# Normalisations at the seams done in the stage ahead, four expert chunks per turn, output products in halves, and the experts' router among the first tiles' scores

## The chip, the cores and the metric

The kernel runs on one core of a Trainium2 chip. The metric is the device time of one execution in microseconds (us), the median of three runs. All times inside the execution are microseconds from the start of the profiled span. PE is the matrix engine, PEld its weight loads, DVE the vector engine, ACT the scalar engine, POOL the GpSimd engine, SP the engine whose queue issues most transfers.

## The reference, cut to what matters

The input has four batches of 512 tokens with 256 features (4 tiles of 128 tokens each). Every batch goes through two sublayers. The weights are shared.

```
# 1. memory attention: 8 heads, 256 memory rows, three steps
Q = layernorm(layernorm_plain(x)) @ Wq.T
for _ in range(3):
    w  = entmax15((xi @ K.T) * beta)      # a root tau per row: sum(max(s - tau, 0)^2) = 1
    xi = w @ V
x = x + concat(xi) @ Wo.T
# 2. transformer block on y = layernorm_plain(x)
h  = rmsnorm(y, ln1);  q, k, v = h @ wq, h @ wk, h @ wv   # 16 heads of 128, causal
y  = y + softmax(q k^T / sqrt(128), causal) v @ wo
t  = rmsnorm(y, ln2)
cw = top-6-of-16 softmax(t @ gate.T), renormalised        # the router
x  = x + y + sum_e cw_e * down_e(silu(t gate_e) * (t up_e)) + shared expert
```

## The kernel before

**Stages.** The program is a setup, the memory attention of batch 0 (the "first stage", names with `_False`), the causal attention of batch 0 (`_first`), and a loop that runs three times: the memory attention of the next batch with the experts of the batch before woven into it (names with `_True` or `_beside`), then that batch's causal attention (`_rest`). Last comes `experts_alone` for batch 3 (`_alone`). Each stage is a block of its own, and the engines meet at its end.

**A turn.** `memory_attention` has six turns: three steps times two pairs of tiles. In a turn DVE, ACT and POOL find the root `tau` for one pair in four evaluations, while PE makes the scores or the output products of the `other` pair. One evaluation k is: ACT and POOL write `r = max(R - tau, 0)` (`sweep`), DVE takes their sums (`sums`, 8 instructions of 512 elements for the pair) and computes a new `tau` in a chain of small instructions (`update`: `newton` for k = 0 and 1, `hermite` for k = 2 and 3). Every update ends in the row L1009, `tau`. Scores come in halves of a tile (`scores(t, s, half)`, 16 matmul records). DVE takes their `maxima`, and ACT copies them to `R` (`save_scores`), which frees their two banks. Before the next step `final` applies the last `tau`, PE transposes (`transpose_r`), and ACT squares into `wT` (`save_weights`). After the third step `project` multiplies with `fold_O`, and DVE adds to `x_all` (L1093, `output`).

**Chunks.** The experts are cut in 25 chunks. A chunk is `up(n)` on PE (12 matmuls of 512 columns, L399, gate half first, then up half), `silu` on ACT (L417), `weigh` on POOL from chunk 3 on (L382), `hide` on DVE (L425), `down(n)` on PE (L409). Gate and up halves have one bank each, so `up(n)` waits for `silu(n - 1)` and, at its middle, for `hide(n - 1)`. With `SLOTS = 5` the turns 0 to 4 hold five chunks each and turn 5 holds none. The order on each engine is written out by hand: each engine runs its instructions in program order.

**Loads.** SP issues the chunk weights `wgu` into three buffers. In `Experts.sync` its order is: chunks 0 to 2, then `store_weights` (it waits for `cwT`, the transposed router weights, stores them to DRAM and waits for that), then the rows `cwB` for `weigh`, then chunk 3 and on, each after the `up` that frees its buffer.

**Router.** `normalise_tokens`, `transpose_tokens`, `keep_tokens`, `products`, `select`, `exponentials` (an Exp on ACT), `normalise`, `transpose` and `keep_transposed` (writes `cwT`) all lie ahead of turn 0. In `experts_alone` they stand in part between the first chunks.

**Seams.** At the start of a memory attention DVE normalises the tokens (L949), PE transposes them (L810) and ACT copies them (`hT_m`). At the start of a causal attention DVE computes statistics (L1382), an inverse root (`inverse_root`: 3 instructions and 4 rounds of 3, each waiting for the one before), `hn` (L1398), PE transposes (L1215), ACT copies to `hT` (L1313), and the first head's q and k products follow (L1235 with `hT_rest`).

## Time and profile before

| what | value |
|---|---|
| median of three runs | 2277.61 us (2275.75 to 2278.07) |
| the profiled execution's own time | 2277.09 us |
| its span | 2275.3 us |
| PE busy / PEld busy | 1940.4 us (85%) / 1552.6 us (68%) |
| DVE busy | 1368.2 us (60%) |
| ACT busy / POOL busy | 1042.7 us (46%) / 676.6 us (30%) |
| mean granted PE clock | 0.94 |

Busy shares are averages over stages with different limits. One pass of the loop lasts about 529 us, and the three passes repeat one another.

### The profile page before, as it was taken

To read this page: it belongs to the slowest core of one execution; us is meant where nothing else is said; L and a number is where in the kernel's file an instruction comes from. 1 tells how busy PE (TensorE), PEld (TensorE's weight loads), DVE (VectorE), ACT (ScalarE), POOL (GpSimd) and SP (SyncE) were. 2 spreads that over 40 slices of the span, in tenths; PEclk is the share of its full clock that TensorE was granted. 3 is DMA by queue.
4 is the path that set the end of the run, shared out by engine and by line. 5 is a ranking of instruction groups with operands and counts; after the bars stand their busy time and mean duration, and the time that the engine had idled before them with its cause. 6 is when DMAs were issued, how large, how long until landed. Compare 5 with 4: busy or idle time off the path is not lost. (4 is left out here: it accounts for less than half of the span.)

```text
span 2275.3 us, 32819 instructions
## 1 busy us (share of the span) xinstructions
PE 1940.4 (85%) x9330; PEld 1552.6 (68%) x9330; DVE 1368.2 (60%) x3720; ACT 1042.7 (46%) x2461; POOL 676.6 (30%) x1040
## 2 busy tenths in 40 slices
PE   5664579998899978998899978999899887999898
PEld 4553466777677765776777766777677765776777
DVE  4799945442888855441888873442688884444211
ACT  1475624442565543441556552443355653444111
POOL 0345413330243312430233431332033330342022
PEclk9878689999999989999999988999999997999899
DMA  2222211101233202110232301110122301110164
GB/s 95 90 87 99 73 41 45 35 28 36 77 109 99 75 10 79 35 35 12 77 102 98 105 13 65 41 35 7 65 93 98 114 27 62 40 35 21 40 203 158
DMA packets 75828, 151.08 MB, mean 66 GB/s; under 512 B 9328, under 2 KB 36720, under 8 KB 75696
## 3 DMA queue, kind: packets, MB, share of 16 engines
q1 hardware_dynamic: 65328, 139.04, 18.6%
q10 hardware_dynamic: 10368, 10.49, 1.4%
q8 instruction: 58, 0.95, 0.2%
q14 instruction: 74, 0.61, 0.1%
HBM read 134.16 MB, written 15.34 MB: 66 GB/s over the span
## 5 line engine op out<-in xcount | busy, mean ns | idle before, releaser
L722 POOL TENSOR_SCALAR r_True<-R_True,tau_True 128x256 f32<-128x256 f32 x432 | 197.6, 476 | 324.1 <-DVE tau_True L1009 324.1
L399 PE MATMUL bank<-tT_hi,wgu 128*128 128x512 f32 x800 | 286.1, 418 | 6.1 <-DMA wgu<-wgu_split 4.5
L982 DVE BATCH_NORM_STATS2 bn_True<-r_True 128x6 f32<-128x512 f32 x432 | 271.6, 693 | 10.9 <-ACT r_True L871 10.1
L382 POOL TENSOR_TENSOR act_g<-act_g,cwB 128x512 f32<-128x512 f32 x88 | 111.9, 1272 | 459.2 <-ACT act_g L417 459.2
L1194 POOL TENSOR_SCALAR prob_rest<-prob_rest,rinv_rest 128x128 f32<-128x128 f32 x192 | 135.8, 724 | 321.8 <-DVE rinv_rest L1361 321.8
L871 ACT ACTIVATE r_True<-R_True,neg_tau_True 128x256 f32<-128x256 f32 x432 | 180.0, 501 | 105.3 <-DVE tau_True L1009 105.3
L760 PE MATMUL bank<-fold_G,wT_True 128*128 128x256 f32 x768 | 174.8, 381 | 17.0 <-ACT R_True L860 17.0
L409 PE MATMUL bank<-wd,hidden 128*128 128x256 f32 x800 | 186.9, 379 | 1.2 <-DVE hidden L425 1.2
L399 PEld LDWEIGHTS bank<-tT_hi,wgu 128*128 128x128 f32 x800 | 152.5, 191 | 42.9 <-DMA wgu<-wgu_split 4.9
L760 PEld LDWEIGHTS bank<-fold_G,wT_True 128*128 128x128 f32 x768 | 144.7, 190 | 42.9 <-ACT R_True L860 22.2
L409 PEld LDWEIGHTS bank<-wd,hidden 128*128 128x128 f32 x800 | 151.9, 190 | 22.9 <-issue 1.6
L860 ACT ACTIVATE R_True<-bank,one_less_max_True 128x256 f32<-128x256 f32 x288 | 112.8, 478 | 118.2 <-DVE one_less_max_True L962 118.2
L399 PE MATMUL bank<-tT_lo,wgu 128*128 128x512 f32 x400 | 159.1, 398 | 0.0
L782 PE MATMUL bank<-ident,R_True 128*128 128x128 f32 x576 | 90.0, 304 | 69.5 <-ACT wT_True L887 51.3
L425 DVE TENSOR_TENSOR hidden<-act_g,bank 128x512 f32<-128x512 f32 x100 | 68.3, 683 | 129.5 <-POOL act_g L382 122.4
L417 ACT ACTIVATE act_g<-bank 128x512 f32<-128x512 f32 x100 | 59.8, 598 | 176.2 <-PE bank L399 176.2
L782 PEld LDWEIGHTS bank<-ident,R_True 128*128 128x128 f32 x576 | 72.3, 155 | 87.3 <-ACT R_True L881 38.6
L1359 DVE TENSOR_REDUCE nmax_rest<-bank 128x1 f32<-128x128 f32 x192 | 94.1, 491 | 59.9 <-PE bank L1252 59.9
L1336 ACT ACTIVATE prob_rest<-bank,nmax_rest 128x128 f32<-128x128 f32 x192 | 101.3, 528 | 59.0 <-DVE nmax_rest L1359 59.0
L1250 PE MATMUL bank<-kT_rest,qT_rest 128*128 128x512 f32 (+3 forms) x384 | 128.0, 455 | 0.0
L1354 DVE COPY v_rest<-bank 128x512 f32<-128x512 f32 x48 | 33.2, 692 | 157.3 <-PE bank L1241 157.3
L956 DVE TENSOR_REDUCE mx_True<-bank 128x2 f32<-128x512 f32 x144 | 98.1, 683 | 38.4 <-PE bank L760 38.4
(302 smaller groups left out, 4073.9 us busy)
## 6 DMA issues: line engine op xcount, KB each, us to landing
wgu<-wgu_split SPq DMA_DIRECT2D x100, 512.0 KB, 3.4
wqkv_rest<-in_wqkv SPq DMA_DIRECT2D x48, 384.0 KB, 3.1
wgu_split<-parts SPq DMA_DIRECT2D x25, 512.0 KB, 2.8
wd<-in_wd SPq DMA_DIRECT2D x100, 128.0 KB, 3.5
cwB<-cw_dram SPq DMA_DIRECT2D x32, 256.0 KB, 4.0
whole<-in_wgu SPq DMA_DIRECT2D x25, 256.0 KB, 3.3
wqkv_first<-in_wqkv SPq DMA_DIRECT2D x16, 384.0 KB, 3.0
wo_rest<-in_wo ACTq DMA_DIRECT2D x3, 2048.0 KB, 10.7
```

The source lines that it names most:

```text
L382: pool.tensor_tensor(self.act_g[:, n % 2, :], self.act_g[:, n % 2, :], self.cwB[:, n % BUFS, :], ALU.mult).then_inc(m.weighted_ready, 1)
L399: last = pe.matmul(self.ps[bank[which]][:, :], self.wgu[:, n % BUFS, w, which, c, :], t[:, c, :], start=(i == 0), stop=(i == len(terms) - 1))
L409: last = pe.matmul(self.ps[4 + t // 2][:, (t % 2) * D:(t % 2 + 1) * D], self.hidden[:, n % 2, t * P:(t + 1) * P], self.wd[:, n % BUFS, :], ...
L722: last = pool.tensor_scalar(r[:, i, j, e, :], R[:, pair[i], j, e, :], BIG, tau[:, i, 2 * j + e:2 * j + e + 1], ALU.min, ALU.max)
L760: last = pe.matmul(bank[:, at:at + MN], lhsT, rhs, start=(c == 0), stop=(c == NC - 1))
L782: last = pe.transpose(bank[:, at + c * P:at + (c + 1) * P], R[:, t, u // 2, u % 2, c * P:(c + 1) * P], ident[:, :])
L860: last = act.activation(R[:, t, u // 2, u % 2, :], ps[score_bank(s, t, u)][:, (u % 2) * MN:(u % 2 + 1) * MN], ACT.Relu, bias=one_less_max[ ...
L871: last = act.activation(r[:, i, j, e, :], R[:, pair[i], j, e, :], ACT.Relu, bias=neg_tau[:, pair[i], 2 * j + e:2 * j + e + 1])
L982: dve.bn_stats(bn[:, k % 2, i, j, :], r[:, i, j, :, :].rearrange("p e n -> p n e")).then_inc(m.stats_done, 1)
L1194: pool.tensor_scalar(prob[:, t, 0:w], prob[:, t, 0:w], rinv[:, t:t + 1], 1.0, ALU.mult, ALU.mult).then_inc(m.prob_ready, 1)
L1250: pe.matmul(ps[t][:, 0:(t + 1) * P], qT[:, t * P:(t + 1) * P], kT[:, 0:(t + 1) * P], start=True, stop=False)
L1336: act.activation(prob[:, t, 0:w], ps[t][:, 0:w], ACT.Exp, bias=nmax[:, t:t + 1], accum_out=rowsum[:, t:t + 1]).then_inc(m.exp_done, 1)
```

## The change

- `SLOTS` goes from 5 to 4: every one of the six turns holds four chunks, and chunk 24 (`LAST`) stands in the end of the last turn. Each engine's order in the turns is written anew. `project` is called for half of the heads, and one tile's product moves from the last turn to behind it.
- `inverse_root` has three rounds in place of four. `hermite` is written with fewer instructions (`SMALL_OPS`: 54 to 49 for a turn).
- The first normalisation of the next stage is made at the end of the stage ahead: token inputs (`normalise_inputs`, `transpose_inputs`, `keep_inputs`) in the setup and around the last causal head, `normalise_states` with its transposes and copies in the tail of the memory attention, three of the four tiles of `normalise_y` at the end of the causal attention, and the fourth (`last_rows`) in the next stage. The first head's weights come in `first_w`, loaded a stage earlier.
- The router's `select`, `exponentials`, `normalise`, `transpose` and `keep_transposed` move from ahead of turn 0 into it.
- The difference of `tT` and its rounded part moves from DVE to POOL, the rounding of `hT` from DVE to ACT. In the causal attention the output product of tile 0 for 15 heads is put ahead of the last head's transposes.

Names of lines in the second kernel differ. The core of the diff (in the turns, `at` is the turn's first chunk):

```diff
-SLOTS = 5
-SMALL_OPS = 54
+SLOTS = 4
+SMALL_OPS = 49
 BIG = 3e38
...
-    for _ in range(4):
+    for _ in range(3):
...
+def load_first(sp, m, io, b):
+
+    if isinstance(b, int) and b == B:
+        return
+    sp.wait_ge(m.qkv_done, b * (3 * H) + 6)
+    sp.dma_start(m.first_w[:, :, :, :], io["wqkv"][0]).then_inc(m.first_w_in, 16)
...
+def normalise_states(dve, m, x_all, b, lo, hi, steps):
+
+    dve.wait_ge(m.x_ready, b * TB + hi)
+    dve.nop(nofuse=True)
...
+    inverse_root(dve, m.root[:, lo:hi, :], m.arg[:, lo:hi, :], m.half[:, lo:hi, :], m.term[:, lo:hi, :], m.lead_step, steps, b)
+    for t in range(lo, hi):
+        dve.tensor_scalar(m.xn[:, t, :], x_all[:, place(b) * TB + t, :], m.mv[:, t, 0:1], m.root[:, t, 1:2],
+                          ALU.subtract, ALU.mult).then_inc(m.hn_ready, 1)
...
         router.load_gate(sp)
+        load_first(sp, m, self.io, b + 1)
...
-            def project(t):
-                pe.wait_ge(m.wT_ready, b * (NS * 4) + (4 * nth(STEPS - 1, t - t % 2 + 1) + 4))
...
+            def project(t, heads):
+                if heads[0] == 0 and t < 2:
+                    pe.wait_ge(m.R_ready, b * (NS * 4) + (NS * 4 + 2))
+                elif heads[0] == 0:
+                    pe.wait_ge(m.x_ready, b * TB + (t - 1))
+                for u in heads:
+                    if u % 2 == 0:
+                        pe.wait_ge(m.wT_ready, b * (NS * 4) + (4 * nth(STEPS - 1, t) + u // 2 + 1))
                     for c in range(NC):
...
                     last_s = s - 1 if pair == PAIRS[0] else s
-                    if last_s >= 0:
+                    if last_s < 0:
+                        scores(other[0], coming, 0)
+                        up(at)
+                        up(at + 1)
+                        scores(other[0], coming, 1)
+                        down(at)
+                        scores(other[1], coming, 0)
+                        up(at + 2)
+                        down(at + 1)
+                        down(at + 2)
+                        if beside:
+                            router.transpose(pe, ident)
+                        up(at + 3)
+                        scores(other[1], coming, 1)
+                    elif coming < STEPS:
+                        up(at)
+                        down(at - 1)
                         transpose_r(other[0], last_s)
-                    up(slot(s, pair, 0))
-                    if coming < STEPS:
                         scores(other[0], coming, 0)
-                    down(slot(s, pair, 0) - 1)
-                    if last_s >= 0:
+                        up(at + 1)
+                        down(at)
                         transpose_r(other[1], last_s)
-                    up(slot(s, pair, 1))
-                    for k in range(1, EVALS):
-                        if coming < STEPS:
-                            scores(other[k // 2], coming, k % 2)
-                        elif k < 3:
-                            project(other[k - 1])
-                        down(slot(s, pair, k) - 1)
-                        if k < EVALS - 1:
-                            up(slot(s, pair, k + 1))
-                    down(slot(s, pair, EVALS) - 1)
-                    up(slot(s, pair, EVALS))
-            if beside:
-                down(STEPS * 2 * SLOTS - 1)
-            for t in PAIRS[1]:
-                transpose_r(t, STEPS - 1)
-            for t in PAIRS[1]:
-                project(t)
+                        scores(other[0], coming, 1)
+                        down(at + 1)
+                        up(at + 2)
+                        scores(other[1], coming, 0)
+                        up(at + 3)
+                        down(at + 2)
+                        scores(other[1], coming, 1)
+                    else:
+                        up(at)
+                        down(at - 1)
+                        up(at + 1)
+                        down(at)
+                        up(at + 2)
+                        down(at + 1)
+                        transpose_r(other[0], last_s)
+                        project(other[0], FRONT)
+                        up(at + 3)
+                        down(at + 2)
+                        project(other[0], BACK)
+                        up(LAST)
+                        transpose_r(other[1], last_s)
+            t2, t3 = PAIRS[1]
+            project(PAIRS[0][1], ALL)
+            transpose_r(t2, STEPS - 1)
+            project(t2, FRONT)
+            transpose_r(t3, STEPS - 1, FRONT)
+            project(t2, BACK)
+            transpose_r(t3, STEPS - 1, BACK)
+            pe.wait_ge(m.wT_ready, b * (NS * 4) + NS * 4)
+            transpose_states(pe, m, ps, ident, b, 0, 2, (2, 3))
+            project(t3, FRONT)
+            down(LAST - 1)
+            down(LAST)
+            project(t3, BACK)
+            transpose_states(pe, m, ps, ident, b, 2, 3, (6, 7))
+            pe.wait_ge(m.hT_by_act, b * (2 * DC + 1) + DC)
+            transpose_states(pe, m, ps, ident, b, 3, 4, (2, 3))
 
...
+                    if beside and last_s < 0:
+                        sweep(pair, 1, s, 0)
+                        chunk(at)
+                        router.exponentials(act)
+                        sweep(pair, 1, s, 1)
+                        save_scores(other[0], coming, 0)
+                        save_scores(other[0], coming, 1)
+                        chunk(at + 1)
+                        sweep(pair, 2, s, 0)
+                        sweep(pair, 2, s, 1)
+                        chunk(at + 2)
+                        save_scores(other[1], coming, 0)
+                        sweep(pair, 3, s, 0)
+                        chunk(at + 3)
+                        sweep(pair, 3, s, 1)
+                        save_scores(other[1], coming, 1)
...
             final(PAIRS[1][0], STEPS - 1, FINAL_DUOS)
+            final(PAIRS[1][1], STEPS - 1, FINAL_DUOS)
             save_weights(PAIRS[1][0], STEPS - 1)
-            final(PAIRS[1][1], STEPS - 1, 0)
             save_weights(PAIRS[1][1], STEPS - 1)
+            keep_states(act, m, ps, stats, b, 0, 2, (2, 3), 0, range(DC))
+            keep_states(act, m, ps, stats, b, 2, 3, (6, 7), 1, range(DC))
+            keep_states(act, m, ps, stats, b, 3, 4, (2, 3), 2, range(1))
             act_n.check()
...
+                    if beside and last_s < 0:
+                        first_sums(pair, s, 0)
+                        first_sums(pair, s, 1)
+                        update(pair, 0)
+                        coming_maxima(coming, other, 0)
+                        router.select(dve)
+                        coming_maxima(coming, other, 1)
+                        chunk(at)
+                        sums(1, 0)
+                        sums(1, 1)
+                        coming_maxima(coming, other, 2)
+                        coming_maxima(coming, other, 3)
+                        update(pair, 1)
+                        router.normalise(dve)
+                        chunk(at + 1)
+                        sums(2, 0)
+                        coming_maxima(coming, other, 4)
+                        sums(2, 1)
+                        chunk(at + 2)
+                        coming_maxima(coming, other, 5)
+                        update(pair, 2)
+                        router.keep_transposed(dve)
+                        sums(3, 0)
+                        sums(3, 1)
+                        coming_maxima(coming, other, 6)
+                        chunk(at + 3)
+                        coming_maxima(coming, other, 7)
+                        update(pair, 3)
...
+            finals(PAIRS[1][0], STEPS - 1)
+            finals(PAIRS[1][1], STEPS - 1)
+            chunk(LAST)
+            output(0)
+            output(1)
+            normalise_states(dve, m, x_all, b, 0, 2, lead)
+            output(2)
+            normalise_states(dve, m, x_all, b, 2, 3, lead)
             if beside:
                 experts.result(dve)
-            output(PAIRS[1])
+            output(3)
+            normalise_states(dve, m, x_all, b, 3, 4, lead)
+            dve.wait_ge(m.hnT_done, b * 3 + 3)
+            dve.tensor_scalar(m.hT[:, 1, 3 * P:4 * P], ps[3][:, 3 * P:4 * P], stats["gains"][:, 2, 1:2], None, ALU.mult).then_inc(m.hT_by_dve, 1)
+            lead.check()
...
+            transpose_inputs(pe, m, ps, ident, b + 1, PAIRS[0], 4)
+            pe.wait_ge(m.wo_in, b * 16 + 16)
+            pe.wait_ge(m.exp_done, b * (H * TB) + (H * TB + 1))
+            pe.wait_ge(m.o_saved, b * H + (H + 1))
+            output(0, range(H - 1))
             transpose_prob(b, H - 1)
             attend(b, H - 1, 1)
-
-            pe.wait_ge(m.wo_in, b * 16 + 16)
+            pe.wait_ge(m.hT_ready, (b + 1) * TB + 2)
+            transpose_inputs(pe, m, ps, ident, b + 1, PAIRS[1], 4)
+            pe.wait_ge(m.o_saved, b * H + (H + 2))
+            output(0, range(H - 1, H))
             pe.wait_ge(m.exp_done, b * (H * TB) + (H * TB + TB))
-            pe.wait_ge(m.o_saved, b * H + (H + 2))
-            for t in range(TB):
-                for h in range(H):
```

**ACT in turn 0 of a loop pass.** First the kernel before, then the changed one. `act_g` is the silu of a chunk, `cw_beside` the router's exponentials, `r_True` the sweep, `R_True` the copy of scores.

```order
L860 ACTIVATE R_True<-bank,one_less_max_True 128x256 x4
L562 ACTIVATE cw_beside<-logits_beside 128x64
L858 REGISTER_ALU
L860 ACTIVATE R_True<-bank,one_less_max_True 128x256 x4
L416 ISA
L417 ACT_TABLE_LOAD
L417 ACTIVATE act_g<-bank 128x512
L871 ACTIVATE r_True<-R_True,neg_tau_True 128x256 x8
```

```order
L1031 ACTIVATE r_True<-R_True,neg_tau_True 128x256 x4
L554 ISA
L555 ACT_TABLE_LOAD
L555 ACTIVATE act_g<-bank 128x512
L678 ACT_TABLE_LOAD
L678 ACTIVATE cw_beside<-logits_beside 128x64
L1031 ACTIVATE r_True<-R_True,neg_tau_True 128x256 x4
```

The exponentials stood ahead of the first chunk's silu, with one table load. Now silu, exponentials and two table loads stand between the two halves of the first sweep, and a third load stands ahead of the second chunk's silu.

**DVE around the copy of `cwT`.** Before, it stands ahead of the first sums of turn 0 (the rows `bn_True<-R_True`). In the changed kernel it stands behind the third update of turn 0 (`tau_True`).

```order
L593 TENSOR_REDUCE cw_sum_beside<-cw_beside 128x4
L595 REGISTER_ALU
L596 RECIPROCAL cw_sum_beside<-cw_sum_beside 128x4
L598 REGISTER_ALU
L599 TENSOR_TENSOR cw_beside<-cw_beside,cw_sum_beside 128x64
L606 COPY cwT<-bank 16x512
L973 BN_STATS bn_True<-R_True 128x6 x6
```

```order
L1193 REGISTER_ALU
L1194 TENSOR_SCALAR tau_True<-neg_tau_True 128x16
L722 COPY cwT<-bank 16x512
L1164 REGISTER_ALU
L1167 BN_STATS bn_True<-r_True 128x6 x2
```

SP's order is the same in both (`cw_dram`, `cwB`, then `wgu` of chunk 3), so what waits for `cwT` there now waits for a row that is three evaluations later.

**PE from the end of the last turn to the end of the stage.** First before, then changed. `R_True` is a transpose of weights, `fold_O` the output product (x16 is one tile), `wd` a `down`, `xn` a transpose of normalised states.

```order
L782 MATMUL bank<-ident,R_True 128x128 x4
L790 MATMUL bank<-fold_O,wT_True 128x256 x32
L770 REGISTER_ALU
L782 MATMUL bank<-ident,R_True 128x128 x4
...
L782 MATMUL bank<-ident,R_True 128x128 x4
L790 MATMUL bank<-fold_O,wT_True 128x256 x32
L668 UNCONDITIONAL_BRANCH
```

```order
L924 MATMUL bank<-fold_O,wT_True 128x256 x16
...
L911 MATMUL bank<-ident,R_True 128x128 x4
L924 MATMUL bank<-fold_O,wT_True 128x256 x8
...
L911 MATMUL bank<-ident,R_True 128x128 x4
L423 MATMUL bank<-ident,xn 128x128 x4
L924 MATMUL bank<-fold_O,wT_True 128x256 x8
L547 MATMUL bank<-wd,hidden 128x256 x4
...
L924 MATMUL bank<-fold_O,wT_True 128x256 x8
L423 MATMUL bank<-ident,xn 128x128 x2
```

Tile 1's product, two `down`s and the transposes of states now stand in the tail, and the last tile's product is cut in two around the `down`s.

## Rows read from the trace of the kernel before

**Rows 1.** Busy time of each engine by stretch: us, busy us (instructions), clock, DMA

```profile
core 0: us, PE busy (x) PEld busy (x) DVE busy (x) ACT busy (x) POOL busy (x), PEclk, DMA share, GB/s
120.70:159.20 38.50, 19.84 (x91) 16.21 (x90) 35.99 (x107) 24.80 (x61) 20.13 (x34) 0.76 0.29 103
304.30:342.20 37.90, 25.95 (x104) 21.10 (x104) 9.08 (x39) 10.63 (x22) 0.00 (x0) 0.73 0.21 70
1080.10:1144.80 64.70, 57.38 (x253) 47.28 (x254) 54.46 (x178) 31.50 (x74) 12.23 (x25) 0.93 0.23 73
1144.80:1189.20 44.40, 40.76 (x198) 34.28 (x197) 38.87 (x113) 27.61 (x65) 17.27 (x29) 1.00 0.32 104
...
1278.00:1322.30 44.30, 40.57 (x197) 34.09 (x196) 38.72 (x112) 27.62 (x65) 17.28 (x29) 1.00 0.23 75
1322.30:1357.80 35.50, 24.19 (x109) 19.85 (x107) 30.65 (x99) 19.37 (x45) 12.22 (x25) 0.83 0.00 1
1357.80:1395.10 37.30, 25.67 (x105) 21.04 (x105) 10.61 (x44) 10.64 (x22) 0.00 (x0) 0.73 0.25 88
```

**Rows 2.** Timeline (start us, us, row), DVE: last update of turns 0 and 5

```profile
1144.66 0.17 DVE L1009 TENSOR_SCALAR tau_True<-neg_tau_True 128x16 f32<-128x16 f32 x1
...
1357.59 0.17 DVE L1009 TENSOR_SCALAR tau_True<-neg_tau_True 128x16 f32<-128x16 f32 x1
```

**Rows 3.** Costliest groups: busy us, mean ns of one, idle before and releaser

```profile
L871 ACT ACTIVATE r_True<-R_True,neg_tau_True 128x256 f32<-128x256 f32 x432 | 180.0, 501 | 105.3 <-DVE tau_True L1009 105.3
...
L860 ACT ACTIVATE R_True<-bank,one_less_max_True 128x256 f32<-128x256 f32 x288 | 112.8, 478 | 118.2 <-DVE one_less_max_True L962 118.2
...
L425 DVE TENSOR_TENSOR hidden<-act_g,bank 128x512 f32<-128x512 f32 x100 | 68.3, 683 | 129.5 <-POOL act_g L382 122.4
L417 ACT ACTIVATE act_g<-bank 128x512 f32<-128x512 f32 x100 | 59.8, 598 | 176.2 <-PE bank L399 176.2
...
L956 DVE TENSOR_REDUCE mx_True<-bank 128x2 f32<-128x512 f32 x144 | 98.1, 683 | 38.4 <-PE bank L760 38.4
```

**Rows 4.** Timeline of a hermite update, its first chained step and its end

```profile
826.45 0.18 DVE L1029 SCALAR_TENSOR_TENSOR z_m_True<-bn_True 128x16 f32<-128x16 f32 x1
...
828.96 0.17 DVE L1009 TENSOR_SCALAR tau_True<-neg_tau_True 128x16 f32<-128x16 f32 x1
```

**Rows 5.** Timeline of the seam into the second loop pass

```profile
1075.52 0.42 DVE L1429 TENSOR_TENSOR y<-y,bank 128x256 f32<-128x256 f32 x1 [6.49 <-PE bank L1304]
...
1080.07 1.38 DVE L949 TENSOR_SCALAR xn_True<-x_all,mean,scale 128x256 f32 x4 [4.13 <-issue]
...
1107.13 3.61 PE L760 MATMUL bank<-fold_A,hT_m_True 128*128 128x256 f32 x16
```

**Rows 6.** Timeline of the last stage, ACT: the router's exponentials between two silus

```profile
2152.59 1.28 ACT L562 ACT_TABLE_LOAD   x1
...
2153.88 0.26 ACT L562 ACTIVATE cw_alone<-logits_alone 128x64 f32<-128x64 f32 x1
...
2154.16 1.28 ACT L417 ACT_TABLE_LOAD   x1
```

**Rows 7.** Timeline of the last stage: from `cwT` to chunk 3's products

```profile
2156.86 0.68 DVE L606 COPY cwT<-bank 16x512 f32<-16x512 f32 x1
...
2165.75 0.80 PE L399 MATMUL bank<-tT_hi,wgu 128*128 128x512 f32 x1 [4.45 <-DMA wgu<-wgu_split]
...
2171.04 2.25 PE L409 MATMUL bank<-wd,hidden 128*128 128x256 f32 x8
```

**Rows 8.** Timeline of a memory attention's tail and the seam behind it

```profile
1369.26 15.93 PE L790 MATMUL bank<-fold_O,wT_True 128*128 128x256 f32 x64 [0.69 <-ACT wT_True L887]
...
1385.22 0.42 DVE L1093 TENSOR_TENSOR x_all<-x_all,bank 128x256 f32 x1 [6.48 <-PE bank L790]
...
1386.10 1.41 DVE L1382 BATCH_NORM_STATS2 bn_d_rest<-x_all 128x6 f32 x4 [0.46 <-PEq L668]
...
1391.32 1.38 DVE L1398 TENSOR_SCALAR hn_rest<-x_all,mv_d_rest,root_rest 128x256 f32 x4
```

614 lines of the change are left out of this document (342 added, 272 removed).

## The prediction, made before the changed kernel was run

> **What bounds the kernel now.** I read the page's busy shares first: PE is busy for 85% of the span, but that is an average. So the second view was the busy time by stretch [rows 1], cut at the rows `tau` that end each turn's last update [rows 2]. The reader is to see three kinds of stretch there. A turn inside a loop pass (1144.8 to 1189.2, and the three behind it, down to 1278.0 to 1322.3) lasts 44.3 to 44.5 us, with PE busy 40.7 and DVE 38.8: both are near full, and PE, with five chunks, is the fuller. The last turn (1322.3 to 1357.8) has no chunk: DVE is busy 30.7 of 35.5 us and sets it, while PE has 11 us to spare. The seams are chains with everything idle: from the last `tau` to the first head's products it is 37.3 us with DVE busy 10.6 and the clock at 0.73, so part of it at 1.2 GHz. Third, the timeline showed what the chains are made of [rows 5, 8], and fourth, `experts_alone`, where the router already stands between chunks, has the prices of what moves into turn 0 [rows 6, 7].
>
> The sum is made against the profiled span, 2275.3 us. The execution's own time is 1.8 us more, and the median of the three runs 0.5 us above that.
>
> **Turns 1 to 4 of a loop pass.** One chunk of five leaves each. PE loses 12 matmuls and a `down`: in the last stage these took 5.3 us at 1.2 GHz for the `up` [rows 7], so 2.65 at 2.4 GHz, and about 1.9 for the `down`. PE goes from 40.7 to about 36.2. DVE loses one `hide`, 0.68 us [rows 3]. The shorter `hermite` is little: its chained part took 2.5 us from first step to `tau` [rows 4], and the new one still has a dozen waits of 0.2 to 0.3 us in a row, some 2.3 us. I take 0.2 us for k = 3, nothing for k = 2, and 0.2 more for instructions that filled gaps. DVE stands at about 37.7, so it becomes the fuller engine. How much idle time remains has no row of its own. A turn of the first stage, with no chunks, left DVE idle for 2.5 us (36.0 of 38.5 [rows 1]); the turns now leave it 5.5. With PE at 36 of 40 the first is nearer. I take 2.7: a turn of 40.4, 4.0 us less. Twelve such turns give 48 us. The ends: 40.2, and 43.2 where the idle time stays.
>
> **Turn 0 gets longer.** Here I count from the block's start at 1080.1 [rows 5]. Now `tau` of evaluation 0 comes at 30.9, and the turn's last at 64.7 [rows 1, 2]. In the changed kernel PE starts with scores at once; four halves of 3.6 us [rows 5], the last tile's transposes and the router's products give the last score at 17.3. DVE then has a maximum (0.7), eight first sums of 0.62 (4.9) and an update (1.6): first `tau` at 24.8, a gain of 6.1. It is lost again in three places.
>
> - Evaluation 1. ACT's order is half a sweep (1.9 with its start), a table load and silu (1.9), a table load and the exponentials (1.55) [rows 6], the second half (1.65), then two score copies (0.8) [rows 3] that free a bank. Only then PE makes the next half (3.6); DVE's maximum (0.7) and its update (2.0) follow. That is 14 us where the trace has 8.7 between the two `tau`. Evaluation 2 waits for the second silu, behind a third table load: about 12.8.
> - The weights. `cwT` is now copied only behind the third update, at about 52. SP holds chunk 3's weights behind it. In the last stage the same order took 8.2 us from the end of that copy to chunk 3's first matmul (2157.5 to 2165.75), and PE waited [rows 7]. PE would stand at `up(3)` until 60.3, with the scores that DVE needs queued behind it.
> - The clock. In that row the wait was followed by an `up` of 5.3 us at 1.2 GHz, and I expect the same here: `up(3)` ends at 65.6, the scores' end, the last maximum and the update (3.6 + 0.7 + 0.2 + 2.6) make 72.7.
>
> So turn 0 ends 8.0 us later, 24 us for three passes; in the first pass the stretch is now 1.9 us shorter, so 26 us in all. The ends: nothing lost if the scores don't stand behind the load, and 4 us more for each pass.
>
> **One rule of the skill on the table loads.** The rows show a load of 1.28 us, and the exponentials start 0.01 us behind its end [rows 6]. The Trainium skill (ScalarE: Activation LUTs, What ACT_TABLE_LOAD costs) prices a switch at that load and a drain of about 1.38 us more, 2.66 in all. By the rows the three loads cost 3.8 us for each pass; by the rule they would cost 8.0. The sum goes by the rows.
>
> **Last turn and tail.** The last turn takes four chunks. DVE gets four `hide` (2.7 us) and had 4.8 idle, and two products for PE's spare 11 us are exchanged for chunks; `final` of two tiles moves in. Laid out row by row the updates stay where they are: 34.9 for 35.5, so 0.5 us less. From its last `tau` to the next products, with PE at 2.4 GHz: tile 1's product ends at 3.8 (it starts before the `tau`); tile 2's transposes, gated by ACT's squares, 2.2; two halves of a product with transposes between, 8.6; squares 1.2; transposes of states 0.7; half a product 3.4; two `down` 3.8; the other half 3.4. That is 27.1, where the two products alone ended at 27.4 (1385.2) [rows 8]: PE's idle time there is filled. Behind the last output the old chain was 6.1 us to `hn` for four tiles [rows 8]. For one tile, with three rounds in place of four, statistics, aggregates and three steps fall off and 3.8 remain; transposes, copies and the block's change add 2.4. So the products start at 33.3 for 37.3: 4.0 us less, 12 for three passes; with the last turns 13.5. Bounds: nothing if PE is slow there as now (clock 0.73), 6 us for each pass if also the products escape 1.2 GHz.
>
> **The rest.** The first stage has no `down` in its tail: 29.5 for 37.9, so 8.4; its `hermite` 1.2; its start moves into the setup, 3 us off and some 1.5 back. Together 11. The last stage starts with one tile's normalisation instead of four: 2.7. The causal heads stay. At their end PE fills 6.5 us of waiting with tile 0's product, but gives back as much for its transposes and for those of `y`, so the block ends where it did; the 4.1 us without any row at the loop's jump [rows 5] stay too.
>
> **The sum.** Turn 0 +25.9, turns 1 to 4 −48, last turns and tails −13.5, first stage −11.1, last stage −2.7: −49.4. The span would be 2225.9, the execution 2227.7, the median 2228.
>
> **The rivals.**
>
> - *The turns don't shrink.* Each `up` still waits in its middle for a `hide`, and half scores behind both sweeps. If the orders, not the work, set 44.3, the 48 us are gone: 2276, no change. For it speaks that PE and DVE are both idle now in every turn; against it, that a turn without chunks lasts 38.5. Chance 0.11.
> - *The turns get longer.* In evaluation 3 `up(3)` and a `down` stand ahead of the last half scores. DVE reaches that `hide` 0.7 us behind update 2, so PE is free 4.0 us behind it, and the bank 4.4 us behind it: 0.4 us of slack. Whatever PE is later goes into the turn. From 4 us on (44.4 for a turn) the gain is gone; at 5.6 us a turn is 46.0, and the time 2295, slower. Against it: PE has less work than now. Chance 0.09.
> - *Turn 0 costs nothing.* The loads or the order in PE's queue hide it: 64.7 as now, −26: 2202. Against it stands the same order's wait in the last stage [rows 7]. Chance 0.12.
> - *The table loads have a drain behind them*, as by the rule above: three loads, three passes, 1.38 us each, 12 us: 2240. The Trainium skill's page is the one named there. Against it the rows' 0.01 us. Chance 0.04.
>
> **How the numbers follow.** My forecast holds 0.64. The likeliest is 2228, its own range 2208 to 2250 (turns 1 to 4 between −50 and −30, turn 0 a few us either way for each pass). The whole range goes from 2200 (turn 0 hidden) to 2264 (turns that keep their idle time, 34 us); it leaves out the first two rivals, 0.20. Within 0.2%, 4.6 us, is about what a measurement can't tell from no change. The forecast, the third and fourth rival are faster (0.80), as is a part of the first (0.04); same 0.05; slower 0.11.
>
> **What would show it.** In the changed profile: turns 1 to 4 of 40 to 41 us with DVE busy for some 37.5; a wait of PE for `wgu` of several us in each turn 0, and first `tau` 25 us behind the block's start, but the last at 70 or more; two Exp-and-silu table loads in a sweep; from last `tau` to the first head's products 33 us. The prediction is wrong if the turns stand near 44, or if no wait for `wgu` is seen in turn 0.

## The result, and the profile after

The changed kernel takes 2223.93 us (median of four runs, 2223.11 to 2224.82) and the kernel before 2277.04 (2275.75 to 2278.07): a ratio of 0.9767, 95% interval 0.975 to 0.9784. The profiled execution has a span of 2222.4 us, 52.9 less than before. The forecast was 2228.

The busy time by stretch, in the columns of [rows 1], is cut at the same events. The first two lines are turn 1 and the tail of the first stage. The third is turn 0 of the second pass from the block's start, and behind it stand turn 1, turn 4, turn 5 and the tail of that pass.

```profile
core 0: us, PE busy (x) PEld busy (x) DVE busy (x) ACT busy (x) POOL busy (x), PEclk, DMA share, GB/s
114.60:152.90 38.30, 24.23 (x98) 19.55 (x97) 34.93 (x101) 25.18 (x61) 18.18 (x32) 0.72 0.25 83
295.10:325.80 30.70, 24.38 (x130) 20.85 (x128) 14.40 (x68) 9.47 (x21) 0.28 (x1) 0.94 0.00 1
1052.00:1127.60 75.60, 58.31 (x242) 46.88 (x242) 50.28 (x152) 31.01 (x68) 15.43 (x28) 0.89 0.22 75
1127.60:1167.70 40.10, 36.42 (x176) 30.46 (x176) 38.10 (x107) 26.89 (x64) 15.99 (x28) 1.00 0.25 88
1247.90:1288.90 41.00, 37.56 (x181) 31.19 (x180) 39.02 (x107) 27.44 (x65) 17.27 (x29) 1.00 0.30 97
1288.90:1325.60 36.70, 32.09 (x159) 26.95 (x159) 32.88 (x95) 21.07 (x48) 16.16 (x28) 1.00 0.16 57
1325.60:1357.30 31.70, 24.16 (x129) 20.76 (x127) 16.30 (x72) 9.36 (x21) 0.31 (x1) 0.99 0.05 17
```

The reader is to see that turn 1 lost 4.3 us (44.4 to 40.1; turns 1 to 4 lost 4.0 on average, turn 4 the least), that DVE (38.1) is now fuller than PE (36.4), and that turn 0 grew from 64.7 to 75.6. The page's group of the `up` matmuls says where PE waits most:

```profile
L537 PE MATMUL bank<-tT_hi,wgu 128*128 128x512 f32 x800 | 293.6, 428 | 47.4 <-DMA wgu<-wgu_split 34.8
```

34.8 us of that is waiting for chunk 3's weights: 10.0 to 10.6 in each pass and 4.0 in the last stage. The timeline of the second pass (start us, us, row) shows it: `cwT` is copied, SP stores it, issues the rows `cwB`, and only then chunk 3's weights; PE gets them 8.0 us behind the copy's end. [Rows 7] are the same sequence in the last stage.

```profile
1105.06 0.67 DVE L722 COPY cwT<-bank 16x512 f32<-16x512 f32 x1
...
1105.76 0.33 SPq L627 DMA_DIRECT2D cw_dram<-cwT  x1
...
1107.41 1.27 SPq L483 DMA_DIRECT2D cwB<-cw_dram  x3
1108.82 0.34 SPq L486 DMA_DIRECT2D wgu<-wgu_split  x1
...
1113.73 0.80 PE L537 MATMUL bank<-tT_hi,wgu 128*128 128x512 f32 x1 [10.02 <-DMA wgu<-wgu_split]
...
1118.37 3.61 PE L888 MATMUL bank<-fold_A,hT 128*128 128x256 f32 x16
...
1119.24 1.28 POOL L520 TENSOR_TENSOR act_g<-act_g,cwB 128x512 f32<-128x512 f32 x1 [10.30 <-ACT act_g L555]
1119.98 2.52 DVE L1167 BATCH_NORM_STATS2 bn_True<-r_True 128x6 f32<-128x512 f32 x4 [11.30 <-ACT r_True L1031]
```

| part | forecast, us | measured, us |
|---|---|---|
| first stage | -11.1 | -16.4 |
| turn 0 from the block's start, three passes | +25.9 | +34.1 (first pass +12.2, then +10.9 and +11.0) |
| turns 1 to 4, three passes | -48 | -48.6 (second pass 177.5 to 161.3) |
| last turns and tails, three passes | -13.5 | -12.8 (second pass 35.4 to 36.7 and 37.3 to 31.7) |
| causal attentions | 0 | -4.4 (the first alone -2.7) |
| last stage | -2.7 | -4.8 |
| span | -49.4 | -52.9 |

The sum came out near its forecast in part by luck: turn 0 cost 8 us more than forecast, and the first stage, the causal attentions and the last stage gave 12 us more.

### The profile page after: what moved, and what is told of

It reads as the page before. It is cut to its first block and busy times, and to the rows that moved or that the text cites. A ratio compares the mean times of both kernels' runs of the same rounds, so it can differ in the third digit from the quotient of the medians.

```text
span 2222.4 us, 33012 instructions
## 1 busy us (share of the span) xinstructions
PE 1917.9 (86%) x9338; PEld 1534.6 (69%) x9338; DVE 1394.5 (63%) x3745; ACT 1043.9 (47%) x2455; POOL 694.9 (31%) x1056
## 5 line engine op out<-in xcount | busy, mean ns | idle before, releaser
L537 PE MATMUL bank<-tT_hi,wgu 128*128 128x512 f32 x800 | 293.6, 428 | 47.4 <-DMA wgu<-wgu_split 34.8
L888 PE MATMUL bank<-fold_A,hT 128*128 128x256 f32 x512 | 126.2, 406 | 29.2 <-issue 9.5
L888 PEld LDWEIGHTS bank<-fold_A,hT 128*128 128x128 f32 x512 | 103.1, 205 | 49.6 <-issue 23.4
## 6 DMA issues: line engine op xcount, KB each, us to landing
wo_rest<-in_wo ACTq DMA_DIRECT2D x3, 2048.0 KB, 10.7
```

Of the source, the lines that this page charges most:

```text
L537: last = pe.matmul(self.ps[bank[which]][:, :], self.wgu[:, n % BUFS, w, which, c, :], t[:, c, :], start=(i == 0), stop=(i == len(terms) - 1))
L888: last = pe.matmul(bank[:, at:at + MN], lhsT, rhs, start=(c == 0), stop=(c == NC - 1))
```

## A row that neither profile was read for

In the middle of an update of turn 2 stands a small DVE instruction of 1.19 us. In other updates the same line takes 0.18.

```profile
1190.99 0.17 DVE L1178 TENSOR_TENSOR bn_True<-bn_True,neg_tau_True 128x8 f32<-128x8 f32 x1
1191.20 0.18 DVE L1180 TENSOR_TENSOR sq_True<-bn_True 128x16 f32<-128x16 f32 x1
1191.30 1.27 POOL L520 TENSOR_TENSOR act_g<-act_g,cwB 128x512 f32<-128x512 f32 x1 [3.51 <-ACT act_g L555]
1191.41 1.19 DVE L1182 SCALAR_TENSOR_TENSOR s_True<-sq_True,bn_True 128x16 f32<-128x16 f32 x1
```

It ends (1192.60) when POOL's `weigh` ends (1192.57). It is the same in the kernel before, where POOL's split of the weights in the first stage does it:

```profile
147.94 1.29 POOL L461 TENSOR_TENSOR parts<-whole,parts 128x512 fp32r<-128x512 f32 x1
148.13 1.13 DVE L997 SCALAR_TENSOR_TENSOR s_False<-sq_False,bn_False 128x16 f32<-128x16 f32 x1
```

I collected every small DVE instruction (usual length up to 0.25 us) that lasted at least 0.15 us longer than is usual for its group: 23 before and 28 after, 15.2 and 24.9 us beyond the usual length in all, and each ends within 0.15 us of the end of a POOL instruction. `BATCH_NORM_STATS2` and `TENSOR_REDUCE` (one input each) keep their usual 0.7 us beside the same POOL instructions; the second reads from PSUM. The Trainium skill (SBUF — State Buffer, Who interferes with whom) has the mechanism: a DVE instruction with two SBUF inputs, or in a mode with two ports, and a GpSimd instruction that reads SBUF share a port pair, which is an exclusive lock. The traces agree for the instructions with two inputs. A `TENSOR_SCALAR` with one input is held too (1.27 us for 0.17); in which mode it ran the trace doesn't show. Whether any of it costs time was a matter for experiments.

## Experiments

The kernel before ran again beside the experiments, with medians from 2276.49 to 2278.14 us, so their medians can be set beside 2223.93 to within about 1 us. An evaluation's duration is counted from one `tau` to the next.

No experiment takes back the seams, the halves of the products or the early router by themselves; what they gave is read from the stretches above.

**1. The wait in turn 0.** In `Experts.sync`:

```
             self.load_d(sp, n)
+        for k in range(2):
+            sp.wait_ge(m.gu_done, b * CH + (k + 1))
+            self.load_gu(sp, k + BUFS)
         router.store_weights(sp)
...
-        for k in range(CH):
+        for k in range(2, CH):
```

> The changed kernel, with one edit: SP waits for the first two chunks' products and loads the weights of chunks 3 and 4 before it stands at the router's transposed weights, not behind them. Theory 1 (that order is what PE waits for in turn 0): the wait for wgu (10.0 us before up(3) in each pass, and the 4.6 us of up(3) at 1.2 GHz behind it) is gone, up(3) takes 2.7 us. Then evaluation 3 of turn 0 is bound by DVE and by the weighing of chunk 3: about 11.5 us instead of 22.5, 11 us for each pass; the last stage gains its own wait and slow up, some 6 us. Together -39: about 2185 us. Rival 2 (the wait only moves: the broadcast rows for chunk 3 still hang on the same chain, and DVE's hide(3) waits for them, with the last update behind it): 5 us for each pass, about 2205. Rival 3 (the load of chunk 3 is slow by itself): no change, 2224.

Measured: 2187.92 us (2185.53 to 2194.88), ratio to before 0.962 (0.9599 to 0.9642), 36 us less than the changed kernel. In the second pass evaluation 3 of turn 0 lasts 12.2 us in place of 22.5, and the clock of turn 0's evaluations is 1.00:

```profile
1066.00:1104.90 38.90, 32.92 (x144) 25.93 (x142) 33.28 (x107) 22.34 (x48) 12.24 (x25) 1.00 0.28 90
```

Theory 1 holds. A piece of rival 2 is there, but cheap: POOL now waits for `cwB`, DVE 0.97 us for POOL, and PE 2.1 us for DVE's `hide`. The first evaluation of turn 5 is also 0.5 to 0.9 us longer; why is open.

```profile
1099.00 1.26 POOL L523 TENSOR_TENSOR act_g<-act_g,cwB 128x512 f32<-128x512 f32 x1 [2.45 <-DMA cwB<-cw_dram]
1100.29 0.69 DVE L566 TENSOR_TENSOR hidden<-act_g,bank 128x512 f32<-128x512 f32 x1 [0.97 <-POOL act_g L523]
1101.04 0.50 PE L540 MATMUL bank<-tT_hi,wgu 128*128 128x512 f32 x1 [2.11 <-DVE hidden L566]
```

**2. Four chunks alone.** The kernel before, with chunk 24 behind the last turn on every engine; all else is old. On PE:

```
-SLOTS = 5
+SLOTS = 4
...
-                    down(slot(s, pair, EVALS) - 1)
-                    up(slot(s, pair, EVALS))
...
+            up(STEPS * 2 * SLOTS)
+            down(STEPS * 2 * SLOTS - 1)
```

> The kernel before, with four chunks per turn in place of five and the last chunk in the tail; router, normalisations, hermite and products as before. Theory 1 (the count of chunks sets turns 1 to 4): 40.4 to 41 us for 44.4, -43 over twelve turns; turn 0 about 2 us less for each pass (-6); the last turn takes four chunks beside both products, 35.5 to 37 (+4.5), and the tail an up and two downs, 37.3 to 42 (+14). Together -30: about 2247. Rival 2 (the order around the halves of scores sets them, and the change's new order is what made them short): turns of 43 or more, 2270 or above.

Measured: 2311.43 us (2309.47 to 2314.84), ratio 1.0155 (1.0138 to 1.0172). That is 35 us more than the kernel before. A turn lasts 44.8 us, with more waiting of PE than before (6.0 us idle for 3.6):

```profile
1197.70:1242.50 44.80, 38.76 (x176) 32.41 (x176) 38.14 (x112) 27.33 (x64) 15.95 (x28) 0.92 0.26 83
```

The list of waits of that turn (engine, what it wrote, for what: us, times, longest) says why:

```profile
PE bank L782 <- DVE R_True L1086: 4.2, 1, 4.2
```

At a turn's start PE waited for the `final` of the first tile. In the kernel before, the fifth chunk stood in that gap, and the same list for one of its turns has no such line; all it has for these transposes of PE is

```profile
PE bank L782 <- ACT wT_True L887: 2.3, 2, 2.0
```

Take the chunk out, and the gap stays. Turns 1 to 4 together last 178.9 us for 177.5. The rest of the loss is the last turn, with four chunks ahead of both products: it went from 35.5 to 49.0 us in each pass, 40 us in all, and a shorter first stage gives some back. So rival 2 holds for turns 1 to 4: fewer chunks alone don't shorten them.

**3. The order alone, taken back.** The changed kernel with PE's start of turns 1 to 4 as it was:

```
-                        up(at)
-                        down(at - 1)
                         transpose_r(other[0], last_s)
+                        up(at)
                         scores(other[0], coming, 0)
+                        down(at - 1)
```

> The changed kernel, with PE's order at the start of turns 1 to 4 put back: the first tile's transposes ahead of up and down, and a down behind the first half scores. Theory 1 (what shortened the turns is that up and down fill PE's wait for the clipped values): PE waits some 3 to 4 us at L911 again, turns 1 to 4 go from 40.1 to 43 or 44 us, 12 times 3 to 4: 2260 to 2270. Rival 2 (the count of chunks is what counts): 40 to 40.5 us for a turn, 2224 to 2229.

Measured: 2279.13 us (2276.01 to 2283.45, ten runs), ratio 1.0011 (1.0001 to 1.002). These three lines are worth 55 us, as much as the whole change gains: the turns of the second pass last 44.5 us on average, the clock falls below 1.00 in them (0.96 in turn 2), and the wait is back.

```profile
1188.30:1232.50 44.20, 37.74 (x176) 31.61 (x176) 38.83 (x106) 27.26 (x64) 16.09 (x28) 0.96 0.25 84
```

```profile
PE bank L911 <- DVE R_True L1262: 4.9, 1, 4.9
```

**4. The order in part, put in.** Experiment 2, and on PE:

```
+                    up(slot(s, pair, 0))
+                    down(slot(s, pair, 0) - 1)
                     if last_s >= 0:
                         transpose_r(other[0], last_s)
-                    up(slot(s, pair, 0))
                     if coming < STEPS:
                         scores(other[0], coming, 0)
-                    down(slot(s, pair, 0) - 1)
```

> The kernel before with four chunks per turn, as in the run before, where turns 1 to 4 stayed at 44.8 us with PE waiting 4.2 us for the first tile's clipped values behind each turn's last tau. One more edit: on PE, up and down of the turn's first chunks stand ahead of those transposes, not behind them. Theory 1 (the fifth chunk only filled that wait; the order must fill it again): the 4.2 us at L782 are gone and turns 1 to 4 last 41 to 42 us, 12 times -3 to -3.8: 2311 goes to about 2270. Rival 2 (ACT's order, with its weights' copies ahead of the first silu, or the halves of scores behind both sweeps, hold the turn): 44 or more stay, 2305 or above.

Measured: 2304.32 us (2297.85 to 2305.34), ratio 1.0124 (1.0107 to 1.0141). The turns of the second pass go from 44.7 to 43.4 us on average, less than half of what theory 1 said. The wait has moved, from DVE's `final` to ACT's squares, whose order is still the old one:

```profile
PE bank L782 <- ACT wT_True L886: 3.4, 2, 2.8
```

So PE's order is necessary (experiment 3) and not sufficient.

**5. The held steps.** POOL's `weigh` waits until the update beside it is over, for chunk 2 of turns 1 to 4 (below), the first chunk of turn 5 and `LAST`, and on DVE two maxima go ahead of the `hide` of chunk 2.

```
+                    if taus:
+                        pool.wait_ge(m.tau_ready, b * (STEPS * 2 * EVALS) + taus)
                     experts.weigh(pool, n)
...
-                        chunk(slot(s, pair, 2))
+                        chunk(slot(s, pair, 2), turn(s, pair) * EVALS + 3 if turn(s, pair) else 0)
```

> The changed kernel, with POOL's weighing held back until the update that it ran beside is over: chunk 2 of turns 1 to 5's predecessors waits for the tau of evaluation 2, the first of the last turn for the tau before it, the last chunk for the last tau; on DVE two maxima go ahead of the hide of chunk 2. Nothing is left out. Theory 1 (a two-input POOL instruction holds off DVE's small steps to its own end: 1.0 us in each of turns 1 to 4, at the last update of turn 4 and of turn 5): no DVE step of an update is longer than 0.26 us, turns 1 to 4 go from 40.1 to about 39.1, turn 5 from 36.7 to 35.7, together 12 + 3 + 3 = 18 us less: 2206. Rival 2 (the hide is now later than the update, and up(3) waits for it in its middle): the gain is given back, 2224, or up to 6 us more. Rival 3 (the long steps are an effect of the record, not of POOL): they stay, and the time too.

Measured: 2223.58 us (2221.89 to 2224.36), ratio 0.977 (0.9753 to 0.9786): no change. The mechanism is shown, since no step of an update in a loop pass is long any more: evaluation 2 falls from 11.2 to 10.1 us, and the last evaluation of turn 5 from 10.45 to 9.49. But evaluation 3 of turns 1 to 4 grows (12.6, 12.4, 12.8 and 13.6 us before; 14.2, 14.0, 14.25 and 14.1 now), so theory 1's sum fails and rival 2 holds: PE's `up(3)` stands ahead of the last half scores, and it now meets the later `hide` in its middle.

```profile
1153.87 0.69 DVE L563 TENSOR_TENSOR hidden<-act_g,bank 128x512 f32<-128x512 f32 x1
1154.62 0.50 PE L537 MATMUL bank<-tT_hi,wgu 128*128 128x512 f32 x1 [0.20 <-DVE hidden L563]
```

That alone is small. From the start of the third half scores to the start of the fourth PE takes 8.6 us in turn 1, for 8.1 in the changed kernel. The rest of what evaluation 2 gave is lost because PE sets evaluation 3: DVE now waits 1.7 us there for PE's scores, 0.3 in the changed kernel.

```profile
DVE mx_True L1143 <- PE bank L890: 1.7, 3, 0.9
```

**6. POOL's split put back** where it stood in the first stage's sweep:

```
                     sweep(pair, 3, s, 0)
+                    if not beside and not last:
+                        chunk(slot(s, pair, 3))
                     sweep(pair, 3, s, 1)
```

(and not behind it).

> The changed kernel, with POOL's fourth chunk of a turn in the first stage (the split of the weights) put back between the two halves of the last sweep, as it stood before the change; the loop passes are untouched. Theory 1 (DVE's update 3 is held off by POOL's cast and subtraction that now run beside it): the step L1182 or its neighbours are 0.6 and 1.1 us long again in place of 0.18, evaluation 3 goes from 10.8 to 12.2 us in four or five turns, +6 to +8 us in all: about 2231. Rival 2 (evaluation 3 is shorter by the new hermite or by the missing fifth chunk): 10.8 stays, and the time is 2224 to 2225.

Measured: 2224.89 us (2221.45 to 2233.59), ratio 0.978 (0.9753 to 0.9808). Evaluation 3 stays at 10.8 us in turns 0 to 3 (turn 4: 12.3 for 12.0). Rival 2 holds, and of its two causes it is the missing fifth chunk: experiment 2 has 10.7 there too, with four chunks, the old order and the old hermite.

**7. The old hermite** in the changed kernel: the function as it was, and

```
-SMALL_OPS = 49
+SMALL_OPS = 54
```

> The changed kernel with the old hermite update, 54 small steps in a turn for 49. Theory 1 (the new one is 0.2 us shorter in each of 24 turns, as the prediction had it): +4 to +5, 2228. Rival 2 (the waits between the steps set both, 2.73 and 2.75 us from the second step to tau in the two profiles, and the old last update leaves one step out): no change or 1 to 2 us less, 2222 to 2224.

Measured: 2227.06 us (2226.56 to 2229.66), ratio 0.9786 (0.977 to 0.9802), so 3.1 us more. Where the updates lie bare it saves nothing: six turns of the first stage last 216.9 us from first to last `tau` (217.1 in the changed kernel) and turns 1 to 4 of the second pass 161.0 (161.3). So the ground of theory 1 fails, though its time is near. In the profiled runs the difference lies in turn 0 (evaluation 1 of the second pass 15.9 us for 14.0, but of the first 14.2 for 15.7; it varies in other kernels too, as the last section says), in the first evaluation of turn 5 of the first pass (10.1 for 8.9) and in its last evaluation in every pass (10.85 for 10.45). Why there was not tried.

**8. The exponentials later.** On ACT in turn 0:

```
                         chunk(at)
-                        router.exponentials(act)
                         sweep(pair, 1, s, 1)
                         save_scores(other[0], coming, 0)
+                        router.exponentials(act)
```

> The changed kernel; on ACT in turn 0 the router's exponentials stand behind the copies of the first half scores, not ahead of the sweep's second half. Theory 1 (the exponentials and their table load, 1.55 us by the rows, are on the path that sets evaluation 1): its 14.0 us become 12.5, and the second silu, with evaluation 2, is not later: -1.5 for each pass, 2219 to 2220. Rival 2 (a drain of 1.38 us stands behind each load): -2.9 for each pass, 2215. Rival 3 (the same load comes back on the way to evaluation 2, or the wait for the weights takes what is saved, since it starts at the same copy): no change, 2224.

Measured: 2221.82 us (2220.62 to 2223.72), ratio 0.9763 (0.9747 to 0.978). Evaluation 1 takes 12.95 us for 14.04 in the second and third pass, nearer to theory 1's 1.5 than to rival 2's 2.9; the first pass goes from 15.7, the long form of the last section, to 12.95. In the end only 2.1 us are gained: in the second and third pass evaluation 3 grows by 0.4 and 0.9 us, a piece of rival 3.

**9. PE's wait for ACT's copy.** On ACT in turns 1 to 4:

```
-                        chunk(at + 2)
                         save_scores(other[0], coming, 1)
+                        chunk(at + 2)
```

> The changed kernel; in turns 1 to 4 ACT copies the second half scores before it does the silu of chunk 2, not behind it. The copy's maxima are done 2.9 us before that silu can start (1188.2 and 1191.1 in the changed profile), and PE waits 1.4 us for the copy. Theory 1 (PE's order sets evaluation 3 of turns 1 to 4, so the held weighing gave nothing): the 1.4 us of PE's wait are gone and evaluation 3 is 0.9 to 1.4 us shorter, 12 times: 2208 to 2213. Rival 2 (DVE is the fuller engine, 38.0 of 40.0 us, and sets the turn): 0.3 us at most for a turn, 2220 to 2224.

Measured: 2218.85 us (2216.77 to 2219.49), ratio 0.9741 (0.9725 to 0.9757), 5.1 us less. Evaluation 3 is 0.4 to 0.7 us shorter in turns 1 to 4 of the second pass: between the two theories, and nearer to the rival.

**10. Together, first try**: experiments 1 and 8, with `weigh` held only ahead of turn 5's first chunk and of `LAST`.

> The changed kernel with the early loads of chunks 3 and 4, the exponentials moved back, and POOL's weighing held only in two places, the first chunk of the last turn and the last chunk. Theory 1 (where no PE work waits for that hide, what the update saves is kept): -36 and -2 as in the runs of the single edits, and 1.0 us less at the last update of turn 5 and of turn 4, 6 us for three passes: 2180. Rival 2 (turn 4's update 3 or the last one is covered by PE, as evaluation 3 was): 2183 to 2186.

Measured: 2178.03 us (2174.45 to 2184.03), ratio 0.9558 (0.9542 to 0.9574). Theory 1 holds. Evaluation 3 of turn 4 takes 12.6 us for 13.6 and that of turn 5 9.5 for 10.45: where no `up` waits for the held chunk, the gain is kept.

**11. Together, second try**: experiments 1, 5, 8 and 9.

> The changed kernel with all of it: early loads, exponentials moved back, the second half scores copied ahead of the silu, and the weighing held back in turns 1 to 4 too, where alone it gave nothing since PE then set evaluation 3. Theory 1 (both engines were near their limit, so each edit needs the other): turns 1 to 4 go from 40.1 to 38.6 to 39.0, 12 times 1.1 to 1.5, beside the -38 of the first two and -3 at the last update: 2166 to 2170. Rival 2 (the later hide stops up(3) in its middle again): turns of 40 or more, 2180 to 2185.

Measured: 2174.25 us (2172.99 to 2176.95), ratio 0.9545 (0.9529 to 0.9561). Turns 1 to 4 last 39.7 us on average: evaluation 2 10.1 to 10.4, evaluation 3 13.2 to 13.3. Neither forecast holds; the turns are nearer to rival 2's 40 than to theory 1's 39.0, and its wait is in the list of turn 2:

```profile
PE bank L540 <- DVE hidden L566: 1.2, 1, 1.2
```

**12. The cause moved, not the weighing held.** Experiment 10 with this on PE in turns 1 to 4:

```
                         scores(other[0], coming, 1)
-                        down(at + 1)
                         up(at + 2)
+                        down(at + 1)
                         scores(other[1], coming, 0)
```

> The kernel of the run with early loads, later exponentials and the two held weighings (2178 us), with one more edit: on PE, in turns 1 to 4, up of chunk 2 stands ahead of the down of chunk 1, not behind it. The up ends 1.9 us earlier, so the silu and POOL's weighing behind it (1191.3 to 1192.6 in the changed profile) come to lie at 1189.4 to 1190.7, ahead of update 2 (1191.0); and the down fills the 1.4 us for which PE waited for ACT's copy. Theory 1 (the held-off step and PE's wait are both due to where that up stands): no long step at update 2 of turns 1 to 4, evaluation 2 of 10.2 us for 11.2, evaluation 3 not longer, turns of 38.6 to 39.1 for 40.1: 2162 to 2167. Rival 2 (PE's other work sets evaluation 3, which grows by what evaluation 2 loses, as when the weighing was held): 40 us for a turn, 2176 to 2179.

Measured: 2157.98 us (2155.21 to 2161.01), ratio 0.9473 (0.9457 to 0.9489): 20 us less than experiment 10, and better than the kernel before by 119 us and than the changed kernel by some 66. Theory 1 holds, and the time is even below its 2162. Turns 1 to 4 last 38.6 us on average, evaluation 2 takes 10.1 to 10.4 us and evaluation 3, which was to be not longer, 12.0 to 12.2 for 12.4 to 12.8 in experiment 10. In turn 2 POOL's `weigh` (it ends at 1160.08) is over before the update's first step:

```profile
1137.00:1175.60 38.60, 36.40 (x176) 30.38 (x176) 36.91 (x106) 26.88 (x64) 16.09 (x28) 1.00 0.28 95
```

```profile
1158.80 1.28 POOL L523 TENSOR_TENSOR act_g<-act_g,cwB 128x512 f32<-128x512 f32 x1 [1.75 <-ACT act_g L558]
1159.45 0.69 DVE L1172 BATCH_NORM_STATS2 bn_True<-r_True 128x6 f32<-128x512 f32 x1
1160.24 0.17 DVE L1183 TENSOR_TENSOR bn_True<-bn_True,neg_tau_True 128x8 f32<-128x8 f32 x1
1160.44 0.18 DVE L1185 TENSOR_TENSOR sq_True<-bn_True 128x16 f32<-128x16 f32 x1
1160.65 0.18 DVE L1187 SCALAR_TENSOR_TENSOR s_True<-sq_True,bn_True 128x16 f32<-128x16 f32 x1
```

How much of the 20 us comes from the freed steps and how much from PE's filled wait no run separates.

## Why the prediction was right or wrong, step by step

**Turns 1 to 4: the size right, the ground wrong.** The step gave 40.4 us, and 40.0 to 41.0 were measured, with DVE fuller than PE as it said. But it argued from the load: a chunk less of work, so a turn less long by the work of a chunk. Experiment 2 took out the same chunk and got 44.8. Experiment 3 put three lines of the old order back and lost 4.2 us for each turn. So the near hit of this term is luck as far as its reason goes. The rows of before could have told it: the turn had PE idle for 3.6 us and DVE for 5.5, so neither set it, and what PE did at a turn's start depended on a `final` that only the fifth chunk covered. The first rival, that the orders set 44.3, described the old kernel rightly; it failed because the change writes new orders, which it did not look at for this wait.

**Turn 0: the mechanism right, 2.9 us too small for the second pass.** The wait for `wgu` was to be 8.2 us behind the copy's end, and is 8.0. Evaluations 1 and 2 were to be 14 and 12.8, and are 14.04 and 12.70. Two terms were mis-sized. The first `tau` comes 26.4 us behind the block's start, not 24.8 (and the terms given for it add up to 24.5): the first 32 records of scores take 8.70 us where two halves at 3.6 were counted (the granted clock was 0.59 in the first 4 us, so they ran in part at 1.2 GHz), and a `TENSOR_SCALAR` is held for 1.27 us by POOL's `keep_rest`. And behind the late `up(3)` came 9.2 us from the scores to `tau`, not 7.1: ACT does chunk 3's silu ahead of the last half sweep, so four of DVE's sums began only at 1119.98 (the row above), which the step left out. The first pass was to grow by 9.9 and grew by 12.2; its evaluation 1 took 15.7. Experiment 1 shows the wait to be worth 36 us with the last stage's.

**The clock behind the wait.** `up(3)` was to take 5.3 us at 1.2 GHz; it took 4.6 (1113.73 to 1118.37), since its last records already took 0.39 us where the first took 0.63. In experiment 1, without the wait, the clock is 1.00 through those evaluations.

**The table loads.** The sum went by a load of 1.28 us without a drain, and evaluation 1 came out at 14.04 by it. The rows of turn 0 show the load between the silu and the exponentials, 0.02 us behind the one and 0.01 ahead of the other:

```profile
1081.53 0.60 ACT L555 ACTIVATE act_g<-bank 128x512 f32<-128x512 f32 x1
1082.15 1.28 ACT L678 ACT_TABLE_LOAD   x1
1083.44 0.26 ACT L678 ACTIVATE cw_beside<-logits_beside 128x64 f32<-128x64 f32 x1
```

Experiment 8 took one load and the exponentials, 1.55 us by rows, off that path and gained 1.1 in the second and third pass. By the rule that was weighed (the Trainium skill, ScalarE: Activation LUTs, What ACT_TABLE_LOAD costs) it would have been 2.9. The trace doesn't agree with it here.

**Last turn and tail: the sum right, its two terms off against each other.** The last turn is 1.2 us longer, not 0.5 shorter: its last update contains a step of 1.13 us held by POOL, and experiments 5 and 10 take 0.96 us out of it. Its first evaluation is 0.6 us longer too, which was not looked into. The tail is 5.6 us shorter, not 4.0. Its clock is 0.99, as the step had assumed, where it had been 0.73. Of the other 1.6 us 1.5 lie in the products: the last ends 25.6 us behind the last `tau` (1325.6), not 27.1, and already tile 1's product, which does not wait for that `tau`, ends 1.9 us behind it and not 3.8.

```profile
1321.70 5.78 PE L924 MATMUL bank<-fold_O,wT_True 128*128 128x256 f32 x26
...
1347.54 3.62 PE L924 MATMUL bank<-fold_O,wT_True 128*128 128x256 f32 x16
```

So what the late `tau` adds to the turn, the tail in part gives back.

**First stage: -16.4 for -11.1.** Three terms were off. The tail takes 30.7 us for a forecast 29.5, so it gives 7.2 and not 8.4. The start gives 4.2 (first `tau` at 78.0 for 82.2) and not 1.5: the 3 us of the normalisation are there and hardly anything is given back, and the setup's last product ends 1.5 us earlier, at 52.6 for 54.1. That end varies: experiments 2 and 4, with the old setup, have 54.4 and 51.6. From the first `tau` to the last it is 5.0 us less where 1.2 were counted, for hermite. Experiment 7 has nothing for hermite there. What was missed is mainly evaluation 3, in turns 0 to 3 10.8 us for 12.0 to 12.2: in turn 1 of the kernel before two small steps were 0.43 and 0.95 us too long, held by POOL's split of the fifth chunk (experiments 2 and 6). In turn 4 it goes the other way, 12.0 for 10.8.

**Last stage: -4.8 for -2.7.** 2.6 us lie ahead of the end of `cwT`'s copy, as forecast, and 2.2 behind it. Of these, 1.0 is `up(3)`, 4.3 us for 5.3, and 0.4 the wait ahead of it; the rest was not looked into, and this part has no experiment.

**Causal attentions: -4.4 for nothing.** The step said that they stay. The first is 2.7 us shorter and the others 0.3 to 0.9; which of the edits there does it was not tried.

## What to carry to other kernels

Before counting what a removed piece of work saves, look at which wait it stands in: here the same chunk was worth nothing until another piece was put into its gap. When a transfer is issued by a queue that waits for a late value, put all that doesn't need the value ahead of it (36 us for three lines here). A held instruction is better freed by moving what causes the overlap earlier than by making the other engine wait.

## What the runs showed of the hardware that was not expected

- POOL's `TENSOR_TENSOR` and `CAST` hold DVE's small two-input instructions, and some `TENSOR_SCALAR`, to their own end: 0.17 us becomes up to 1.27. 24.9 us of the changed kernel lay in such steps beyond their usual length, but removing most of them in experiment 5 (8.3 us left) gave nothing, and in experiment 12 it came together with a filled wait of PE for 20 us.
- Evaluation 1 of turn 0 took 12.9 us in some passes and 14.2 to 15.8 in others of one kernel (experiments 10 to 12), and 15.7 in the first pass of the changed kernel for 14.0 in the others. In the long one looked at, of experiment 11, the granted clock is 0.50 from 1070 to 1075 while PE is busy; PE had waited 2.8 us for ACT just before. In experiment 8, with 12.95 us, the low stretch lay earlier (0.72 from 1066 to 1072), in scores ahead of the first `tau`. What places it stays open. The first evaluation of turn 5 varies as well, from 8.9 to 10.1 us in the runs that don't hold the weighing ahead of it.
